# Key tiles of consecutive tokens, shorter diagonal halves and an own-token gather on GpSimd in a transformer layer

## The edit

A group of 512 tokens is now four tiles of 128 consecutive tokens. In each tile the core's own 32 come first, then the 32 of each other residue. Key tiles 2 and 3 of a diagonal group so hold no token that the group's first 64 own queries may see, and half 1 of a diagonal step starts 64 queries later, in scores, exponentials, sums and values. The mask covers 64 columns for each of the two tiles, and is the same for both halves. The own tokens of a group are no longer in one piece of `xnfm`: GpSimd copies them from four places into one of two new tiles `own`, after the group's fourth evacuation, and the store to `xn_d` reads `own`. The copies stand in GpSimd's queue ahead of its loads of Wq.

```diff
--- before.py
+++ after.py
@@ -67,7 +67,7 @@
     rw = dram("rw", [128, NCH * 8], F32, "ExternalInput")
     tabk = dram("tabk", [NG, 128, 1024], F32, "ExternalInput")
     tabq = dram("tabq", [NB, 128, 1024], F32, "ExternalInput")
-    maskt = dram("maskt", [128, 512], BF16, "ExternalInput")
+    maskt = dram("maskt", [128, 128], BF16, "ExternalInput")
     ident = dram("ident", [128, 128], BF16, "ExternalInput")
     yt = dram("yt", [D, NO], F32, "ExternalOutput")
 
@@ -141,7 +141,7 @@
         s_x = sems("x_in", 5)
         s_st, s_ag, s_sq = sem("ln_stats"), sem("ln_aggr"), sem("ln_sqrt")
         s_rc, s_nb, s_norm = sem("ln_rcp"), sem("ln_bias"), sem("ln_norm")
-        s_xt, s_xev = sem("xt_done"), sem("xt_evac")
+        s_xt, s_xev, s_own = sem("xt_done"), sem("xt_evac"), sem("own_copied")
         s_tab = sems("tab_in", 2)
         s_k, s_v = sem("k_mm"), sem("v_mm")
         s_r1, s_rope, s_vc = sem("rope_parts"), sem("rope_done"), sem("v_copy")
@@ -206,7 +206,7 @@
         idb = put("idb", 128, BF16)
         ones_b = put("ones_b", 128, BF16)
         ones_f = put("ones_f", 128, F32)
-        msk = put("msk", 512, BF16)
+        msk = put("msk", 128, BF16)
         c_shift = put("c_shift", 1, F32)
         c_eps = put("c_eps", 1, F32)
         comb = put("comb", 4 * NB, F32)
@@ -227,6 +227,7 @@
         at0 = [tokens]
         xbuf = [put(f"xbuf{i}", D, F32, at0) for i in range(5)]
         xnt = [put(f"xnt{i}", D, BF16, at0) for i in range(4)]
+        own = [put(f"own{i}", D, BF16, at0) for i in range(2)]
         assert at0[0] <= shared
         tab = [put(f"tab{i}", 1024, F32, tab_at) for i in range(2)]
         at1 = [shared]
@@ -274,9 +275,14 @@
         xr = [put(f"xr{i}", 512, F32, at4) for i in range(3)]
         outb = [put(f"outb{i}", 512, F32, at4) for i in range(3)]
 
-        def pair(ap, a):
-
-            c0 = 128 * max(a, 0)
+        def first_query(s):
+
+            u, blk, h, kg, half, a = steps[s]
+            return 128 * a + 64 * half if a >= 0 else 0
+
+        def pair(ap, s):
+
+            c0 = first_query(s)
             return view(ap, c0, [(512, 2), (1, 512 - c0)])
 
         def stage2_done(e):
@@ -298,6 +304,15 @@
             for t in range(4):
                 e.dma_start(out=wvb[:, D * t:D * t + D],
                             in_=wv[:, D * t:D * t + D]).then_inc(s_wv[t], 16)
+
+
+            for g in range(NG):
+                e.wait_ge(s_xev, 4 * (g + 1))
+                if g >= 2:
+                    e.wait_ge(s_xnst[g % 2], 16 * (g // 2))
+                e.tensor_copy(view(own[g % 2], 0, [(128, NCH), (32, 4), (1, 32)]),
+                              view(xnfm[g % 2], 0, [(512, NCH), (128, 4), (1, 32)])
+                              ).then_inc(s_own, 1)
 
             def load_tile(w):
                 if w >= NRING:
@@ -363,9 +378,9 @@
             for g in range(NG):
                 load_tab(g + 1)
 
-                e.wait_ge(s_xev, 4 * g + 1)
+                e.wait_ge(s_own, g + 1)
                 e.dma_start(out=xn_d[g // 4][:, :, (g % 4) * 128:(g % 4) * 128 + 128],
-                            in_=view(xnfm[g % 2], 0, [(512, NCH), (1, 128)])
+                            in_=view(own[g % 2], 0, [(128, NCH), (1, 128)])
                             ).then_inc(s_xnst[g % 2], 16)
                 for n in range(4 * g + 12, 4 * g + 16):
                     load_x(n)
@@ -828,8 +843,8 @@
             def mask(s):
                 u, blk, h, kg, half, a = steps[s]
                 e.wait_ge(s_exp, s + 1)
-                part = view(esb[s % 3], 128 * a, [(512, 2), (1, 128)])
-                e.tensor_tensor(part, part, view(msk, 256 * half, [(128, 2), (1, 128)]),
+                part = view(esb[s % 3], first_query(s), [(512, 2), (1, 64)])
+                e.tensor_tensor(part, part, view(msk, 0, [(64, 2), (1, 64)]),
                                 MUL).then_inc(s_mk, 1)
 
             def add_up(s):
@@ -843,7 +858,7 @@
                     e.tensor_copy(acc[:, :], esb[s % 3][:, :]).then_inc(s_sum, 1)
                 else:
                     e.wait_ge(s_sum, s)
-                    e.tensor_tensor(pair(acc, a), pair(acc, a), pair(esb[s % 3], a),
+                    e.tensor_tensor(pair(acc, s), pair(acc, s), pair(esb[s % 3], s),
                                     ADD).then_inc(s_sum, 1)
 
             def fold_sums(u):
@@ -958,7 +973,7 @@
                     e.wait_ge(s_xt, n + 1)
                     if t == 0 and g >= 2:
                         e.wait_ge(s_v, 4 * (g - 1))
-                        e.wait_ge(s_xnst[g % 2], 16 * (g // 2))
+                        e.wait_ge(s_own, g - 1)
                     e.copy(view(xnfm[g % 2], 128 * t, [(512, 8), (1, 128)]),
                            view(ptx[n % 2][0], 0, [(128, 8), (1, 128)]))
                     e.copy(view(xnfm[g % 2], 4096 + 128 * t, [(512, 8), (1, 128)]),
@@ -1011,8 +1026,8 @@
                 if s >= 3:
                     e.wait_ge(s_pv, s - 2)
                     e.wait_ge(s_sum, s - 2)
-                c0 = 128 * max(a, 0)
-                e.activation(pair(esb[s % 3], a), view(psS, c0, [(512, 2), (1, 512 - c0)]),
+                c0 = first_query(s)
+                e.activation(pair(esb[s % 3], s), view(psS, c0, [(512, 2), (1, 512 - c0)]),
                              AF.Exp, bias=c_shift[:, :], scale=SCALE).then_inc(s_exp, 1)
 
             def tanh(u):
@@ -1034,8 +1049,10 @@
 
 def _group_order(r):
 
-    j = 4 * np.arange(128)
-    return np.concatenate([j + q for q in [r] + [q for q in range(4) if q != r]])
+
+    i = 4 * np.arange(32)
+    tile = np.concatenate([i + (r + k) % 4 for k in range(4)])
+    return np.concatenate([128 * t + tile for t in range(4)])
 
 
 def make_in_maps(x, Wq, Wk, Wv, Wo, router_w, sh_gate, sh_up, sh_down,
@@ -1082,9 +1099,10 @@
         own_b = own.reshape(NB, 512)
         m["tabq"] = np.ascontiguousarray(
             np.concatenate([cos2[:, own_b], sin2[:, own_b]], axis=2).transpose(1, 0, 2))
-        keys = _group_order(r).reshape(4, 128)
+        keys = _group_order(r)[:256].reshape(2, 128)
+        queries = 4 * np.arange(64) + r
         m["maskt"] = np.ascontiguousarray(
-            (keys.T[:, :, None] <= keys[0][None, None, :]).reshape(128, 512)
+            (keys.T[:, :, None] <= queries[None, None, :]).reshape(128, 128)
         ).astype(ml_dtypes.bfloat16)
         in_maps.append(m)
     return in_maps
```

## The computation

```python
# x: [2, 8192, 2048], float32
xn = layernorm(x)
q = rope(xn @ Wq)                  # 16 heads of 128
k, v = rope(xn @ Wk), xn @ Wv      # 4 key/value heads, each for 4 query heads
scores = q @ k.T / sqrt(128)       # causal: key token <= query token
attn = softmax(scores) @ v @ Wo
ffn = shared_mlp(xn) + comb_w[:, None] * routed_mlp(xn)   # INTER 8192 and 1024, silu gates
out = x + attn + ffn
# comb_w: sum of the softmax over the two largest of 8 router logits
```

## Where the time went without the edit

| what | before |
|---|---|
| device time of three runs | 5054.31, 5196.16 (median), 5809.38 us |
| profiled execution: its own time | 5052.92 us |
| its span (slowest of 8 cores; the others from 5029.0) | 5051.4 us |
| TensorE (PE) busy | 4905.8 us, 97% |
| VectorE (DVE) busy | 2804.2 us, 56% |
| ScalarE (ACT) busy | 1732.4 us, 34% |
| GpSimd (POOL) busy | 77.1 us, 2% |
| chain that ended last: PE, DMA, DVE | 92%, 3%, 3% |
| granted TensorE clock, both dies | 0.996 |

### One profiled run, no edit

One profiled execution on the slowest core, in us unless ns is written; L12 is line 12 of the kernel. 1 busy time (PEld: TensorE's weight loads), 2 busy tenths in 40 slices (PEclk: granted clock), 3 DMA queues, 4 the chain that ended last, 5 costly groups with the idle time before them and its releaser, 6 DMA issues.

```text
span 5051.4 us, 74739 instructions; the slowest of 8 cores (5029.0 to 5051.4 us)
## 1 busy us (share of the span) xinstructions
PE 4905.8 (97%) x23974; PEld 2313.0 (46%) x24456; DVE 2804.2 (56%) x3801; ACT 1732.4 (34%) x1898; POOL 77.1 (2%) x148
## 2 busy tenths in 40 slices
PE   6999899999999999999999999999999999999999
PEld 3555344444444444444444444444444444444444
DVE  5777577676666666666566656666444444444000
ACT  5566001333333333333443434443333333332000
POOL 0000000000000000000000000000000000000000
PEclk9999999999999999999999999999999999999999
DMA  7666543454454545445453333335556755855654
GB/s 221 201 203 197 154 95 79 115 138 119 113 137 111 138 113 129 120 110 135 107 123 93 97 96 88 85 97 168 181 179 194 248 179 179 257 174 174 227 182 145
DMA packets 289384, 745.45 MB, mean 148 GB/s; under 512 B 60912, under 2 KB 122608, under 8 KB 244976
## 3 DMA queue, kind: packets, MB, share of 16 engines
q1 hardware_dynamic: 268272, 606.41, 38.0%
q0 software_dynamic: 20736, 134.23, 14.1%
HBM read 778.27 MB, written 142.61 MB: 182 GB/s over the span
## 4 chain that ended last, share of the span: by engine, by line
PE 92%; DMA 3%; DVE 3%; issue 1%; ACT 0%; DVEq 0%; SPq 0%; another core or an unknown queue 0%; ACTq 0%
PE bank L695 23%; PE bank L674 19%; PE bank L664 19%; PE bank L614 9%; PE bank L629 9%; PE bank L535 4%; PE bank L523 4%; PE bank L585 3%; DMA ring<-wdo_b 2%; PE bank L506 1%; DVE rinv L865 1%; DMA xbuf<-xb 1%; DMA q_d<-qst 1%; DMA rwf<-rw 0%; ACT esb L1015 0%
## 5 line engine op out<-in xcount | busy, mean ns | idle before, releaser
L1015 ACT ACTIVATE esb<-bank,c_shift 128x1024 bf16<-128x1024 f32 (+3 forms) x1280 | 1264.3, 988 | 2299.8 <-PE bank L614 1763.9
L846 DVE TENSOR_TENSOR acc<-acc,esb 128x1024 f32<-128x1024 f32 (+3 forms) x1216 | 1282.5, 1055 | 663.9 <-ACT esb L1015 596.9
L695 PE MATMUL bank<-slot,ring 128*128 128x512 bf16 x5502 | 1271.9, 380 | 23.7 <-DMA ring<-wdo_b 16.9
L674 PE MATMUL bank<-xn,ring 128*128 128x512 bf16 x4514 | 1103.6, 380 | 6.1
L664 PE MATMUL bank<-xn,ring 128*128 128x512 bf16 x4509 | 1098.9, 379 | 6.3
L695 PEld LDWEIGHTS bank<-slot,ring 128*128 128x128 bf16 x5632 | 550.8, 98 | 671.9 <-issue 24.0
L629 PE MATMUL bank<-esb,kvr 128*128 128x512 bf16 (+3 forms) x2490 | 665.0, 346 | 25.7 <-DVE esb L832 24.7
L674 PEld LDWEIGHTS bank<-xn,ring 128*128 128x128 bf16 x4608 | 449.7, 98 | 519.0 <-issue 4.3
L664 PEld LDWEIGHTS bank<-xn,ring 128*128 128x128 bf16 x4608 | 448.7, 98 | 513.3 <-issue 0.2
L614 PE MATMUL bank<-qt,kvr 128*128 128x512 bf16 (+1 forms) x2558 | 680.5, 348 | 2.4 <-DVE qst L750 1.8
L614 PEld LDWEIGHTS bank<-qt,kvr 128*128 128x128 bf16 x2560 | 250.8, 98 | 305.8 <-issue 5.4
(11 more groups left out here) (64 smaller groups left out, 1564.3 us busy)
## 6 DMA issues: line engine op xcount, KB each, us to landing
kvr<-kv_d SPq DMA_DIRECT2D x640, 256.0 KB, 3.7
ring<-wdo_b SPq DMA_DIRECT2D x128, 1024.0 KB, 5.7
ring<-wgu POOLq DMA_DIRECT2D x72, 1024.0 KB, 8.8
xbuf<-xb SPq DMA_DIRECT2D x64, 1024.0 KB, 8.7
ring<-wdo_b SPq DMA_DIRECT2D x64, 768.0 KB, 4.7
slot<-act_d SPq DMA_DIRECT2D x44, 1024.0 KB, 13.3
act_d<-ao SPq DMA_DIRECT2D x288, 128.0 KB, 3.4
wdo_b<-wdo POOLq DMA_DIRECT2D x32, 1024.0 KB, 14.2
```

The costliest lines, as they stand in the source:

```text
L674: mm = e.matmul(psU, ring[w % NRING][:, D + c * 128:D + (c + 1) * 128], xn[blk][:, c * 512:(c + 1) * 512], start=(c == 0), stop=(c == NCH ...
L695: mm = e.matmul(psG[j % 2], ring[w % NRING][:, (i - lo_c) * 128:(i - lo_c + 1) * 128], slots[g % NSLOTS][:, (i % 8) * 512:(i % 8) * 512 + ...
L846: e.tensor_tensor(pair(acc, a), pair(acc, a), pair(esb[s % 3], a), ADD).then_inc(s_sum, 1)
L1015: e.activation(pair(esb[s % 3], a), view(psS, c0, [(512, 2), (1, 512 - c0)]), AF.Exp, bias=c_shift[:, :], scale=SCALE).then_inc(s_exp, 1)
```

## Forecast, written ahead of the run

TensorE was taken as the limit in attention (97% busy over the span). From 5053 us, 26 us for narrower matmuls and 4 us for mask waits came off and 8 us for late loads and copy went on: 5031 us, range 5008 to 5058.

## Timing with the edit

New time over old: 0.9955, so close to no change.

Each kernel was executed nine times; the medians are 5165.0 us after and 5196.16 us before. In five of the nine executions after (5165.0 to 6009.77 us) the cores of one die or both ran at a lower granted clock, and six of the nine before were as long (5160.89 to 6037.94 us), so the comparisons and stage tables here leave such executions and dies out. Of the changed kernel the others took 5027.12, 5028.25, 5029.08 and 5039.21 us, of the kernel before 5054.04, 5054.31 and 5056.78 us. The ratio is 0.9955, with a 95% interval from 0.9943 to 0.9968: a small gain, and clear of the noise.

What follows compares the result with a forecast made beforehand.

Steps and rivals of the forecast that it cites:

- 30 us off for stage 3: Attention: 26 us less from 1024 matmuls each 64 columns narrower, and 4 us less waiting for masks.
- 8 us on for a later stage 2: End of key and value stage: late Wq loads cost some 7 us, the extra copy 1 to 2 us.
- the 1 us that the forecast held back: Attention: taken off the 27 us of narrower matmuls, since the narrowest, now 64 columns, may not gain all.
- 4 were forecast: Attention: of TensorE's 24.7 us of waits for masks, 4 us were counted as gain.
- The masks did not halve, as the forecast had put it: Attention: the forecast said that the masks halve from 291 ns.
- The copies hide: Key and value stage: GpSimd's copies, a few us each in a 28 us group, were expected to hide.
- The strongest way to the other side: Copies over 10 us slow VectorE, Wq comes late, transition costs some 45 us, end at 5070 us; slower by over 2%: 0.03.

## Review

### Why the forecast of the gain held and that of the time did not

The forecast was 5031 us with a range of 5008 to 5058 us: from the profiled execution of before, 5053 us, 30 us off for stage 3 and 8 us on for a later stage 2.

The median on all nine executions came out at 5165.0 us, far outside that range. The step that failed is the base of the sum: it started at 5053 us, an execution with all clocks at 0.996 or more, although the median of the kernel before stood at 5196.16 us among times up to 5809.38 us. The forecast said it was meant for executions like the profiled one, and the range left no room for the others, of which five of nine came, from 5165.0 to 6009.77 us. How many come is not steady either: the medians over all executions of the four kernels tried afterwards lay between 5022.6 and 5343.1 us. For those like the profiled one the number held: the four took 5027.12 to 5039.21 us, and the ratio of 0.9955 is the forecast's 5031 / 5053 = 0.9956. That agreement is in part luck, as its +8 us came by another way than the forecast's.

**Main cause.** The kernel is 0.45% faster because TensorE, which sets the end of the attention stage, streams 64 columns less in each of 1024 matmuls, half of them score and half value products. Two widths of one matmul in the profile before, 379 ns at 512 columns and 219 ns at 128, give 26.7 ns for 64 columns and 27.3 us in all. The narrowest, now 64 columns wide, measured 193 ns, and the next matmul started 29 ns behind it, where 56 ns pass at 128 columns. So it lost nothing, and the 1 us that the forecast held back for it was not needed. With only the 512 score products made wide again, stage 3 grew by 13 to 15 us and the kernel took 5042.09 and 5044.65 us in its two fastest executions, instead of a median of 5028.7. With all of the second halves wide again, stage 3 took 4228.1 us, as before the change (4227.9), instead of 4193.6.

**Stage 3 gained 34 us where 30 were forecast.** Beside the 27.3 us of columns, TensorE's waits for masks fell from 24.7 to 21.7 us, 3.0 where 4 were forecast. The other 4 us are not assigned: its waits for down weights fell from 16.9 to 14.7 us on the slowest cores, but their medians over the eight cores are 13.8 and 13.5 us. The masks did not halve, as the forecast had put it: with half the columns one went from 291 to 224 ns. Two points, 256 and 128 elements per partition, give some 157 ns that do not depend on the size. The Trainium skill ("VectorE: DVE Perf Modes", section "The TRN2 errata — SBUF-src ops pay a fixed extra latency per instruction") says that operations which read SBUF are slower than their specification by a fixed cost for each instruction and not by a factor; these two durations agree with it, as half of 291 would be 146 ns. It cost little here: each mask that TensorE waited for by more than 0.3 us had started straight behind another VectorE instruction, often a running sum, which itself went from 1.22 to 1.08 us.

**Stage 2 lost 8.7 us where 8 were forecast, by another way.** The forecast had the two late loads of Wq add 7 us to the reloads of the own tokens that they run beside, and a copy ahead of the last token store add 1 to 2 us. Neither happened, and that the sum came out near is luck. The copy took 1.89 us inside a wait that was there anyway. The Wq loads were issued just ahead of the last store of keys and values, 1 MB, and this store landed after 14.4 us instead of 5.7. The token store stands behind it in the same queue, and the reloads wait for the token store: they were issued 15.7 us after it, against 6.5 before. Moving the two loads to 443 us, with the copies left in place, made these times 6.3 and 7.1 us, brought the reloads from 543.1 back to 533.9 us, and brought the kernel to 5020.38 to 5024.02 us, 7.6 us under the change by the medians. The reloads themselves took no longer, a median of 19.9 us before and 19.5 us after. The Trainium skill ("DMA: Bandwidth & Descriptors", section "Queues, rings and completion order") says that each DMA engine serves the queues with work for it in turn, a packet at a time. The trace agrees: from 530 to 538 us 194 packets of the Wq loads and 212 of the store moved, and one of Wq lasted 0.52 us on average, one of the store 0.09.

**What did hold.** The copies hide: 2.23 us on average in a group of 31.2 us (the forecast had 28), and with copies and key order but neither short halves nor late loads stage 2 took 256.6 us against 257.2 before, and stage 3 4228.4 us against 4227.9. The strongest way to the other side, copies over 10 us that slow VectorE and a Wq that comes too late, did not come up: the longest copy took 2.4 us, and TensorE has no wait for Wq.

### What to carry to other kernels

When TensorE sets the end of a stage, price a narrower matmul by the difference of two widths in the profile and multiply: so priced, half of the columns were worth 13.7 us, and putting them back measured 13 to 15. When work is put in front of a queue's loads, look for what the moved loads will now run beside: here it was not the large reload but the stores whose landing releases it. Before a time is named, see which executions its number will be taken from.

### What the runs showed of the hardware

Two loads that GpSimd issued, 512 KB each as landed and read as float32, held up what SyncE's queue got just behind them. A 1 MB store landed 14.4 us after its issue, against 5.7 us before and 6.3 us with the loads moved away. By the packets' durations the loads took 8.4 us of the 16 DMA engines' time and the store 2.9 us (256 x 0.523 / 16 and 512 x 0.090 / 16, an estimate), and the store's packets ended 11.9 us after the first one of Wq. The 512 KB store in pieces of 256 bytes behind it released its waiter 6.0 to 7.3 us after its issue over the eight cores before, and 12.7 to 15.7 us over those after.

GpSimd's copies, of 128 x 2048 bf16 each, took 1.89 us in five cases and 2.38 us in the eleven in which VectorE had begun an addition with two inputs in SBUF 0.06 us ahead. Twice in stage 1 VectorE began such an addition just behind the copy instead (timeline of the kernel after, one case of either kind):

```profile
119.30 0.69 DVE L765 TENSOR_TENSOR kvt<-t,t 128x512 bf16<-128x512 f32 x1
119.36 2.38 POOL L313 COPY own<-xnfm 128x2048 bf16<-128x2048 bf16 x1 [38.84 <-ACT xnfm L979]
...
275.36 1.89 POOL L313 COPY own<-xnfm 128x2048 bf16<-128x2048 bf16 x1 [28.82 <-ACT xnfm L979]
...
275.65 2.14 DVE L765 TENSOR_TENSOR kvt<-t,t 128x512 bf16<-128x512 f32 x1
```

In the first case the copy is the longer one, by 0.49 us. In the second the addition took 2.14 us instead of 0.69 and ended 0.5 us behind the copy. TensorE didn't wait for it. The Trainium skill ("GPSIMD Engine Reference", section "1. Specifications") says that GpSimd shares its SBUF interfaces with VectorE and contends with instructions of two SBUF inputs; the trace agrees.

TensorE's clock fell around the long waits at the start of stage 2. Windows of the kernel after (stretch in us: length, busy time and count of PE, PEld, DVE, ACT and POOL, granted clock, share and GB/s of DMA):

```profile
525.00:553.00 28.00, 28.00 (x131) 12.67 (x130) 10.59 (x16) 2.35 (x4) 2.86 (x3) 1.00 0.76 187
553.00:600.00 47.00, 25.02 (x100) 10.16 (x98) 14.47 (x22) 0.59 (x1) 0.54 (x1) 0.75 0.76 248
```

From 553 to 600 us the granted clock was 0.75, against 0.82 before, and the first matmuls behind the wait of 19.6 us start 0.43 us apart, the 1.2 GHz level, where at 2.4 GHz they start 0.22 us apart. What that costs on top of the waits differs from core to core. On core 5, 19 query products before and 32 after lasted over 0.6 us instead of 0.38; its waits for rotations and reload grew by 7.2 us and its stage 2 by 10.0. On core 1 there were 12 in both, and 6.9 us of longer waits made stage 2 7.0 us longer.
